# Pacing the second batch's gathers from the first layer's step 3, and moving the pieces of ELU into the upper cells of steps 1 and 2

**Profile.** How to read it: one execution, slowest core, us unless ns; L and a number is a source line. 1 busy time by engine, 2 the same in 40 slices (tenths; PEclk the granted TensorE clock), 3 DMA queues, 4 the chain that set the end, 5 groups by cost and what they waited for, 6 DMA issues and landing times. The chain is left out here.

```text
span 1041.0 us, 15682 instructions
## 1 busy us (share of the span) xinstructions
PE 1020.7 (98%) x6129; PEld 628.0 (60%) x6129; DVE 810.0 (78%) x1135; ACT 667.4 (64%) x1029; POOL 352.6 (34%) x353
## 2 busy tenths in 40 slices
PE   9899999999999999999999999999999999999997
PEld 7544444567445666677445567776544577766645
DVE  5788898886768888777777897777786887878654
ACT  3666344577555777777664777777674577777743
POOL 7651264544241255562342155554433000000000
PEclk9899999999999999999999999999999999999999
DMA  9410100000101010000010110000010100000001
GB/s 257 105 18 1 32 3 3 2 2 2 25 10 41 3 33 3 3 2 2 2 32 8 35 34 3 2 3 2 2 32 1 41 19 14 1 1 1 1 1 41
DMA packets 32092, 21.43 MB, mean 21 GB/s; under 512 B 19629, under 2 KB 25865, under 8 KB 32019
## 3 DMA queue, kind: packets, MB, share of 16 engines
q1 hardware_dynamic: 21223, 19.25, 6.4%
q0 software_dynamic: 9984, 1.12, 2.8%
q10 hardware_dynamic: 812, 0.07, 0.1%
HBM read 9.92 MB, written 4.19 MB: 14 GB/s over the span
## 5 line engine op out<-in xcount | busy, mean ns | idle before, releaser
L1976 PE MATMUL acc<-h_part,wh 128*128 128x512 f16 x1824 | 445.9, 380 | 0.0
L1976 PEld LDWEIGHTS acc<-h_part,wh 128*128 128x128 f16 x1824 | 160.4, 98 | 217.2 <-issue 53.6
L742 POOL DMA_INDIRECT feat<-in_L_rec_region_tbl,region_idx x160 | 172.7, 1079 | 194.2 <-PE acc L1976 106.9
L742 POOL DMA_INDIRECT feat<-in_L_rec_poi_tbl,poi_idx x120 | 132.6, 1105 | 127.0 <-PE acc L1976 69.2
L1386 DVE TENSOR_TENSOR gates<-acc,emb_gates 128x512 f32<-128x512 f32 x239 | 157.5, 684 | 23.1 <-PE acc L1976 20.2
L942 ACT ACTIVATE gates<-gates,gate_bias,unscale 128x512 f32<-128x512 f32 x168 | 128.2, 806 | 66.6 <-DVE gates L1386 66.6
L1967 PE MATMUL acc<-h_part,wh 128*128 128x512 f16 x624 | 148.6, 379 | 0.3
L927 ACT ACTIVATE gates<-acc,gate_bias,unscale 128x512 f32<-128x512 f32 x110 | 82.1, 781 | 82.6 <-PE acc L1976 65.0
L1961 PE MATMUL acc<-x_in,wx 96*128 96x512 f32 x239 | 132.6, 561 | 0.7 <-DVE gates L1386 0.7
L1967 PEld LDWEIGHTS acc<-h_part,wh 128*128 128x128 f16 x624 | 59.9, 98 | 75.5 <-issue 3.6
L2010 PE MATMUL aux<-t_part,w_form 128*128 128x256 f16 x816 | 94.6, 273 | 0.0
(11 more groups left out here) (239 smaller groups left out, 1450.6 us busy)
## 6 DMA issues: line engine op xcount, KB each, us to landing
out<-y SPq DMA_DIRECT2D x16, 256.0 KB, 2.1
x_in<-conv_hi SPq DMA_DIRECT2D x56, 64.0 KB, 2.0
feat<-in_L_rec_region_tbl,region_idx POOLq DMA_INDIRECT x160, 2.4
w<-in_L_rec_W SPq DMA_DIRECT2D x4, 512.0 KB, 7.1
w_nat<-in_L_rec_Whh SPq DMA_DIRECT2D x2, 1024.0 KB, 9.6
w<-in_L_rec_W SPq DMA_DIRECT2D x1, 2048.0 KB, 12.1
feat<-in_L_rec_poi_tbl,poi_idx POOLq DMA_INDIRECT x120, 2.4
x_in<-conv_lo SPq DMA_DIRECT2D x28, 64.0 KB, 2.0
```

What stands on the lines that cost most here:

```text
L742: pool.indirect_dma_start(out, None, tables[k], bass.IndirectOffsetOnAxis(ap=rows, axis=0)).then_inc(landed, DMA)
L1976: mm = nc.tensor.matmul(bank, wh[:, own_w, a, c, rows], h_part[layer][:, s.read_slot, b, c, :], start=False, stop=(c == HK - 1 and a == LO))
```

**Timings so far.**

- time, median of 3: 1043.27 us (1042.46 to 1044.26)
- profiled execution: 1042.8 us, span 1041.0 us
- TensorE (PE) busy: 1020.7 us (98%), 6129 matmuls
- VectorE (DVE) busy: 810.0 us (78%)
- ScalarE (ACT) busy: 667.4 us (64%)
- GpSimd (POOL) busy: 352.6 us (34%)
- mean granted TensorE clock: 0.997
- x_in<-conv_hi, 64 KB, issue to landing: 2.0 us (median of 56)

**Task.**

```python
rp = jnp.concatenate([region_tbl[region_idx], poi_tbl[poi_idx]], -1)
nv = jnp.concatenate([rp @ W_rp + b_rp, coords @ W_co + b_co], -1)
conv = jax.nn.elu(conv(nv, conv_w) + conv_b)                 # 2048 x 8 x 32
emb = jnp.tanh(jnp.concatenate([car_tbl[car_idx], week_tbl[week_idx], time_tbl[time_idx]], -1))
x = jnp.concatenate([conv, jnp.broadcast_to(emb[:, None, :], ...)], -1)   # 59 wide
# each LSTM step: g = xt @ Wih.T + h @ Whh.T + bias; i, f, gg, o = split(g, 4)
#                 c = sigmoid(f) * c + sigmoid(i) * tanh(gg); h = sigmoid(o) * tanh(c)
h = lstm_layer(x, Wih0, Whh0, bih0, bhh0)
h = lstm_layer(h, Wih1, Whh1, bih1, bhh1)
return ((h[:, -1, :] @ W1 + b1) @ W2 + b2) @ W3 + b3         # 2048 x 512
```

**Patch.** For the second batch alone the list of tiles that pace its gathers loses its first 8 (the second layer's cell of step 1), and so begins at the first layer's step 3. The nine pieces of ELU keep their order. Pieces 0 to 2, which stood between the sums of the lower cell of step 2, and pieces 3 and 4 go to new places in the upper cell of step 1. Pieces 5 to 8 go from the upper cell of step 1 to that of step 2 (`ends_x` marks it). The issue of the 12 DMAs and TensorE's wait for them are not touched.

```diff
--- before.py
+++ after.py
@@ -75,6 +75,7 @@
         self.feeds = None
         self.early = False
         self.makes_x = False
+        self.ends_x = False
         self.fill = None
         self.spread = False
         self.after_spread = None
@@ -211,6 +212,7 @@
                 low = lower(t + 1, fast(t - 1))
                 if t + 1 == FIRST_OF_ALL:
                     low[1].x_part = 2
+                low[1].ends_x = t == FIRST7 + 1
                 yield low
                 yield "upper", fast(t), low[1]
         low = lower(last_t - 1, fast(last_t - 3))
@@ -803,7 +805,7 @@
                     pool.wait_ge(emb_turned, n)
                     if n == 1:
                         pool.wait_ge(idx_ready, 3)
-                    begun = list(pace(n, [(1, 1), (0, 3), (1, 2), (0, 4), (1, 3), (0, 5), (1, 4), (0, 6)]))[:-4]
+                    begun = list(pace(n, [(1, 1)] * (n > 1) + [(0, 3), (1, 2), (0, 4), (1, 3), (0, 5), (1, 4), (0, 6)]))[:-4]
                     rows = GR * (2 + 2 * WIN)
                     tiles = (begun[i * len(begun) // rows] for i in range(rows))
                     gather_emb(0, GR)
@@ -1614,10 +1616,8 @@
                     t_forms(plain_tail)
                     add_embeddings(s, *places[3])
                     t_low(plain_tail)
-                    for k, place in enumerate(places[4:]):
+                    for place in places[4:]:
                         add_embeddings(s, *place)
-                        if s.makes_x and k < 3:
-                            elu_piece(chunk_of(s.batch, 1), s.batch, k)
 
             def part_sums(s, k):
                 steps, copies = s.fast * STEPS7, s.fast * COPIES7
@@ -1630,31 +1630,34 @@
 
             def upper(s, low):
                 def x_piece(piece):
-                    if low.makes_x:
+                    if low.makes_x and piece < 5 or low.ends_x and piece >= 5:
                         elu_piece(chunk_of(low.batch, 1), low.batch, piece)
 
-                x_piece(3)
+                x_piece(0)
+                x_piece(1)
                 both_ig(low)
                 both_fc(low)
                 both_c(low)
                 if s.feeds is not None:
                     split_emb(s.feeds)
-                x_piece(4)
+                x_piece(2)
+                x_piece(5)
+                x_piece(6)
                 both_h(low)
+                x_piece(7)
                 if low.forms is not None:
                     t_forms(low)
                 both_lo(low)
+                x_piece(8)
                 part_sums(s, 0)
                 if low.forms is not None:
                     t_low(low)
                 part_sums(s, 1)
                 part_sums(s, 2)
-                x_piece(5)
-                x_piece(6)
+                x_piece(3)
+                x_piece(4)
                 part_sums(s, 3)
-                x_piece(7)
                 both_ig(s)
-                x_piece(8)
 
             def rest(s):
                 both_ig(s)
```

**Effect.** The kernel now needs 0.99% more time.

The kernel after takes 1053.61 us (median of 6 runs, 1052.49 to 1054.76) against 1043.31 us before (now the median of 6 runs as well): a ratio of 1.0099, 95% interval 1.0086 to 1.0112, or 10.3 us slower. The prediction was 1049.3 us, 1046.3 to 1051.5: the right side, and too small by 4.3 us. The profiled execution took 1054.41 us, with a span of 1052.6 us against 1041.0.

The account below looks back on a forecast made before the run. TensorE, busy 1020.7 of 1041.0 us, sets the time: copy waits gone gain 1.42 us a batch, late x costs about 3.4, a net loss of 2.0 a batch, 6.0 over three, giving 1049.3 us (1046.3 to 1051.5).

Parts of the forecast that it names:

- the last of the sum: Lower cell of step 4: TensorE waits about 3.4 us for x, a net loss of 2.0 us a batch, 6.0 over three.
- The rest of the sum: Late x at the lower cell of step 4 less the copy waits that go: 6.0 us lost over three batches.
- two of its terms: The gain from copy waits in the upper cells, 4.3 us, and TensorE's wait for x, about 3.4 us a batch.
- The six waits of TensorE for ScalarE's copies: Upper cells, each of three batches: 0.77 us in step 1 and 0.65 in step 2 go, 4.3 us in all.
- The last piece of ELU: Piece 8 (conv_lo), upper cell of step 2: ends near 392.0, x lands near 401.0, TensorE, ready at 397.6, waits about 3.4 us.
- the 10.2 of the forecast: TensorE's wait for late x before the lower cell of step 4, about 3.4 us in each of three batches.
- The net loss: Wait for x of about 3.4 us less the 1.42 us gained: 2.0 us a batch, 6.0 over three.
- The pacing: A few gathers of the first batch altered, off TensorE's path: counted as nothing, within 0.5 us.
- The way named for the other side: Step 2's state and DMA issue 3.5 us sooner, no x wait, 4.3 us gain, 1039.0 us; faster by over 0.2%: 0.05.

**Why the prediction had the side right and the size wrong.**

The main cause: with the last pieces of ELU in the upper cell of step 2, the 12 DMAs of x begin 22.5 us later (392.05 instead of 369.56 us), and TensorE, which wants all 12 before the lower cell of step 4, waits for them in each of three batches, 3.39, 2.58 and 2.56 us, and then runs at the lower clock level for some time. Delaying those DMAs alone in the kernel before, with nothing else changed, took it from 1042.82 to 1052.85 us: 10.0 us, where the whole change cost 10.3 (1043.31 to 1053.61). Letting the cell wait for the three DMAs that it reads instead of all 12 took the changed kernel to 1040.17 us.

The step that failed is the last of the sum: it ended with the end of the wait and put what comes behind it at nothing. TensorE then ran for some time at half its clock, which cost 1.68 us in each of three batches, 5.0 us in the profiled execution. The rest of the sum, +6.0 us, is close to the measured +6.4, but partly by luck, as two of its terms were too large and cancel.

Point by point:

- The six waits of TensorE for ScalarE's copies were to go, a gain of 1.42 us a batch and 4.3 in all. All six are gone, but only two thirds of the gain came. The wait in the upper cell of step 1 gave 0.94 us from start to start (19.20 to 18.26; idle time reads a little short, as a start can come 0.2 us before the modelled end of the matmul before it). That in the upper cell of step 2 gave nothing, since a new wait took its place.
- That new wait, left out of the sum, stands ahead of a product in the upper cell of step 2: 0.42 us of idle time in each batch. The product needs VectorE's first two sums of parts. The last two pieces of ELU, 0.43 and 0.69 us long, now stand ahead of these, and the second sum ended only at about 394.3, when the product started (394.36). That these two pieces are the cause is read from the timeline and was not tested alone. With x out of the way this cell took 19.08 us, exactly as before, so the new wait cancels the whole gain of the second copy wait.
- The last piece of ELU was to end near 392.0, x to land near 401.0, and TensorE to wait about 3.4 us. In the second batch this came out: 391.98, a start at 401.86, and 3.39 us of wait. But two misses cancel there: TensorE was ready at 398.46 and not at 397.6 (the new wait is most of it), and x was 0.9 us late as well, since two of the DMA issues took 2.07 us instead of 1.23. In the other two batches x came as forecast (21.9 us behind the start of step 2's upper cell), and the wait was 2.6 us. Counted from start to start, late x cost 9.3 us in three batches, beside the 10.2 of the forecast.
- The net loss was to be 2.0 us a batch, 6.0 over three. Here the sum failed: it had no term for what TensorE's clock does behind a wait. The granted clock was 1.00 up to the end of the wait and 0.57 to 0.61 over the 4 us behind it, and the cell took 14.09 us instead of 12.41: 1.68 us a batch, 5.0 us in the profiled execution. With 12 throwaway matmuls in each gap the clock stayed at 1.00, the cell took 12.43 us, and the kernel came to 1050.32 us with more work in it. Without the clock's 5.0 us the stages add up to +6.4 us (9.3 for late x less 2.8 for the copy wait that went, before rounding). The Trainium skill, "TensorE: Matmul & The Clock Gate", Part 1, says that "the default state is throttled, and activity releases the throttle"; the trace agrees, with a clock of 0.57 behind the gap and of 1.00 where matmuls filled it.
- The pacing was counted as nothing. Right: alone it took 1042.81 us, beside 1042.82.
- The way named for the other side was x in time and a gain of 4.3 us, 1039.0. Once the cell waits for its own x alone, the kernel comes near it (1040.17 us), with a gain of 2.65 us; the new wait is most of the difference. That gain is real, and the wait for x with what follows it, some 13 us, is about five times as large.

The two effects don't simply add. Delaying the DMAs alone costs 10.0 us, and the rest of the change gains 2.65, yet the whole costs 10.3. Part of this may be noise: the intervals of the three ratios reach 1.0 to 1.8 us to either side. In the profiled executions, from the start of the upper cell of step 1 to the start of the lower cell of step 4, the whole change is 0.4 to 0.6 us a batch better than the delay alone (53.38 against 53.97 us in the second batch): a TensorE that arrives sooner mostly waits longer. And the low clock came three times with the whole change and once with the delay alone, which costs the whole change 2 x 1.68 = 3.4 us more. How often the clock falls in a mean run wasn't settled; the runs' mean clocks were 0.992 to 0.995 with the whole change and 0.993 to 0.996 with the delay alone, and a mean clock also holds what happens in the opening (0.94 over the first 60 us of the kernel before, 0.97 in the kernel after).

**What to carry to other kernels.**

Before moving the last link of a chain of work later, follow it to its consumer: here the piece itself was 0.69 us, but 12 DMA issues of 0.6 us each and 2.0 us of landing stood behind it, 9.0 us in all. A wait should cover what its reader reads; one semaphore for 12 transfers made the cell of step 4 wait for the x of steps 5 to 7 as well, and splitting it turned a loss of 10.3 us into a gain of 2.65 us. When a change puts an idle gap of 2 to 3 us into a TensorE that was busy for 98% of the time, price the slow matmuls behind the gap as well as the gap: here the gaps cost 9.3 us and what followed them 5.0.

**What the hardware did that I had not expected.**

- Behind a gap the granted clock sometimes fell and sometimes did not. With the DMAs delayed alone, gaps of 2.04 and 2.06 us had a clock of 1.00 and of 0.64 over the next 4 us, and one of 3.01 us had 1.00. In the changed kernel gaps of 3.39, 2.58 and 2.56 us all had the low clock behind them. The fall itself came after TensorE had started again, by 0.3 to 1.1 us in the four cases. What decides whether it comes was not found.
- Filling the gap with 2.75 us of useless matmuls paid: 36 matmuls more, and 2.8 us less, each kernel against its own before (3.3 us between the medians as they stand).
- The SyncE queue spends 0.59 us on the issue of one 64 KB DMA, and now and then much more (2.07 us for two at 397.07). In the second batch this put 0.8 us on the wait. In the kernel before all 12 took 0.51 to 0.62 us in every batch; in each of the four kernels that issue them some 22 us later, one was slow in the second batch. The cause wasn't found. The last of the 12 was issued at 399.81 and TensorE started at 401.86, 2.05 us later. The Trainium skill, "DMA: Bandwidth & Descriptors", "Anatomy of one DMA — SWDGE (gpsimd) path", gives about 2.0 us as the fixed part of a DMA that GpSimd issues; these are issued by SyncE, and the trace's 2.05 us from issue to start is close to it.
